# A convolution and attention kernel on eight cores: its first block with two banks for the chunks' features and one more chunk convolved on TensorE

### Which function is being tuned?

```python
# x: (32, 56, 56, 64) float32; kernel: (3, 3, 64); f, g: (64, 8); h: (64, 64)
k = kernel * mask                    # mask is 0 at the centre tap, 1 elsewhere
x = depthwise_conv_same(x, k) + x
B, H, W, C = x.shape                 # N = H * W = 3136 positions
xf = x.reshape(B, N, C)
f = jnp.einsum('bnc,cd->bnd', xf, kernel_f)
g = jnp.einsum('bnc,cd->bnd', xf, kernel_g)
h = jnp.einsum('bnc,cd->bnd', xf, kernel_h)
s = jnp.einsum('bnd,bmd->bnm', g, f)
beta = jax.nn.softmax(s, axis=-1)
o = jnp.einsum('bnm,bmc->bnc', beta, h).reshape(B, H, W, C)
return gamma * o + x
```

### Which lines change?

- The features of the first pair's chunks go to one of two banks by the chunk's parity (`acc_ps[:, c % 2]`) instead of one.
- Chunk 2 is convolved on TensorE like chunk 1 (9 matmuls), in pieces between the first units. VectorE convolves chunks 0 and 3 instead of 0, 3 and 5; GpSimd 4, 5 and 6 instead of 2, 4 and 6.
- ScalarE makes the first 20 of the 24 products for GpSimd instead of all, two after each of the first four exponentials; GpSimd makes the other four itself.
- The products for values of odd chunks and of the last positions ("extra") move from a bank of their own into free columns of the score banks, in units 1, 8, 12 and 16.
- The order of features, turns and units in TensorE's and ScalarE's streams, and of splits and sums in VectorE's, is changed accordingly; features of chunk c + 1 are made right behind the turn of chunk c, and their values are kept one or two exponentials later.
- In the first block the sums of units 18 and later go into PSUM (`acc_ps`) instead of SBUF; the two accumulators in SBUF are joined at unit 18 and added to it at the end.
- VectorE's shift and copy of the second block's queries come at units 16 and 18, and TensorE's sample and turn for them at 17 and 19 instead of 18 and 20.

```diff
@@ -70,16 +70,18 @@
 SLOTS = 10
 TURNED_FIRST = 2
 STACKS = BLOCKS
-PE_CONV = 1
-DVE_CONV = [0, 3, 5]
-POOL_CONV = [2, 4, 6] + list(range(BLOCKS, ALL))
+PE_CONV = [1, 2]
+DVE_CONV = [0, 3]
+POOL_CONV = [4, 5, 6] + list(range(BLOCKS, ALL))
 TAP_SLOTS = 8
-EARLY_PRODUCTS = 12
+PRODUCTS = 20
 WARMING, WARMING_COLS = 3, 336
 UNITS_AHEAD = 2
-EARLY_SUMS = [0, 0, 0, 4, 8, 11, 16]
+EARLY_SUMS = [0, 4, 7, 9, 12, 16, 0]
+FIRST_IN_BANKS = 18
 EXTRA_AT = 14
-FIRST_SAMPLE, FIRST_TURN = 18, 20
+EARLY_EXTRA = {1: 1, 8: 3, 12: 5, 16: 6}
+FIRST_SAMPLE, FIRST_TURN = 17, 19
 ALWAYS = ("denominators", "keep_denominators", "sample", "shift", "invert")
 
 
@@ -155,7 +157,7 @@
             self.begin[a] = d
             for k, m in enumerate(dve_units(a)):
                 if a == 0:
-                    self.dve[a, m] = d + k // 2 + 1 if k < 4 else d + k - 1 + (m > join_at(a))
+                    self.dve[a, m] = m // 2 + 1 if m < 4 else max(m, FIRST_IN_BANKS + 1) - 1 if m >= FIRST_IN_BANKS else m - 1
                 else:
                     self.dve[a, m] = d + max(k, 1) + (a == LAST and m > join_at(a))
             d = self.dve[a, FULL - 1]
...
@@ -236,27 +238,23 @@
         self.acc_ps = ps("acc_ps", [128, 2, 512])
         self.turn_ps = ps("turn_ps", [128, 2, 512])
 
-        self.early_y = self.o_of(0)
-        self.early_made = self.acc_ps[:, 0, :]
-        self.early_h = self.acc_ps[:, 1, :]
 
     def o_of(self, a):
         return self.turn_ps[:, a % 2, :]
 
-    def extra_of(self, B, u):
-
-        if B < BLOCKS:
-            return self.early_h[:, 0:2 * CH].rearrange("p (i n) -> p i n", i=2)
+    def extra_of(self, u):
         return self.s_ps[:, u % 2, :, 448:512]
 
+    def early_y(self, c):
+        return self.o_of(0) if c == PE_CONV[0] else self.early_made(c)
+
+    def early_made(self, c):
+        return self.acc_ps[:, c % 2, :]
+
     def prep_of(self, a):
 
 
         return self.turn_ps[:, (a + 1) % 2, :]
-
-    def made_of(self, a):
-
-        return self.prep_of(a) if a else self.early_made
 
     def den_of(self, a):
 
@@ -274,6 +272,8 @@
 def extra_in(a, m):
 
 
+    if a == 0:
+        return EARLY_EXTRA.get(m)
     B = a + BLOCKS - 1
     return B if m == EXTRA_AT and BLOCKS <= B < ALL and has_extra(B % BLOCKS) else None
 
...
@@ -463,16 +463,17 @@
 
         @block.tensor
         def _(pe):
-            def convolve_tap(k):
+            def convolve_tap(B, k):
 
                 r, c = (TAPS + [(1, 1)])[k]
                 if k == 0:
-                    pe.wait_ge(s[f"x_loaded_{PE_CONV - 1}"], 16)
-                    pe.wait_ge(s[f"x_loaded_{PE_CONV}"], 16)
+                    pe.wait_ge(s[f"x_loaded_{B - 1}"], 16)
+                    pe.wait_ge(s[f"x_loaded_{B}"], 16)
                     pe.wait_ge(s["ident_set"], 2)
+                    after(pe, s["h_kept"], B - 1)
                 pe.wait_ge(s["diag_set"], min(k + 1, len(TAPS)))
-                mm = pe.matmul(mem.early_y[:, 0:BP], mem.diag[:, k, :] if k < len(TAPS) else mem.ident[:, :],
-                               tap_view(mem, PE_CONV, r, c), start=(k == 0), stop=(k == len(TAPS)))
+                mm = pe.matmul(mem.early_y(B)[:, 0:BP], mem.diag[:, k, :] if k < len(TAPS) else mem.ident[:, :],
+                               tap_view(mem, B, r, c), start=(k == 0), stop=(k == len(TAPS)))
                 if k == len(TAPS):
                     mm.then_inc(s["conv_pe"], 1)
 
@@ -483,6 +484,10 @@
                 pe.wait_ge(*y_made(s, B))
                 if B == 0:
                     pe.wait_ge(s["w_loaded"], 16)
+                if B < BLOCKS:
+
+                    after(pe, s["h_kept"], B - 1)
+                    after(pe, s["stacked"], 2 * (B - 1))
                 for t, first in enumerate(feature_tiles(c)):
                     col = B * BP + first
                     cols = FGH if t < NT - 1 else FG
...
@@ -647,44 +652,51 @@
 
                 pe.wait_ge(s["consts_set"], 1)
                 for _ in range(WARMING):
-                    pe.matmul(mem.early_y[0:CH, 0:WARMING_COLS], mem.ones[:, :],
+                    pe.matmul(mem.o_of(0)[0:CH, 0:WARMING_COLS], mem.ones[:, :],
                               mem.ones[:, 0:1].to_broadcast([128, WARMING_COLS]), start=True, stop=True)
 
-                for k in range(5):
-                    convolve_tap(k)
-                features(0, mem.early_made)
-                for k in range(5, len(TAPS)):
-                    convolve_tap(k)
+                taps = iter([(B, k) for B in PE_CONV for k in range(len(TAPS) + 1)])
+
+                def convolve_taps(n):
+                    for B, k in islice(taps, n):
+                        convolve_tap(B, k)
+
+                convolve_taps(6)
+                features(0, mem.early_made(0))
+                convolve_taps(3)
                 turn_features(0, mem.prep_of(0))
-                convolve_tap(len(TAPS))
+                convolve_taps(2)
                 sample(0, mem.prep_of(0))
-                pe.wait_ge(s["h_kept"], 1)
-                features(1, mem.early_made)
-                extra(1)
+                features(1, mem.early_made(1))
                 turn_queries(0, mem.prep_of(0))
                 scores(0)
                 scores(1)
+                convolve_taps(2)
                 pe.wait_ge(s["queries_kept"], 1)
                 turn_features(1, mem.prep_of(0))
-                pe.wait_ge(s["h_kept"], 2)
-                features(2, mem.early_made)
                 scores(2)
+                unit(0)
+                convolve_taps(2)
+                unit(1)
+                convolve_taps(3)
+                unit(2)
+                features(2, mem.early_made(2))
+                unit(3)
+                done = 4
                 for c in range(2, BLOCKS):
 
 
                     early = done
+                    while c > 2 and done < early + UNITS_AHEAD:
+                        unit(done)
+                        done += 1
+                    pe.wait_ge(s["features_kept"], c)
+                    turn_features(c, mem.prep_of(0))
+                    if c + 1 < BLOCKS:
+                        features(c + 1, mem.early_made(c + 1))
                     while done + 3 < tiles_until(c - 1):
                         unit(done)
                         done += 1
-                        if done == early + UNITS_AHEAD:
-                            pe.wait_ge(s["features_kept"], c)
-                            turn_features(c, mem.prep_of(0))
-                            if c + 1 < BLOCKS:
-                                pe.wait_ge(s["h_kept"], c + 1)
-                                features(c + 1, mem.early_made)
-                                if has_extra(c + 1):
-                                    pe.wait_ge(s["extra_kept"], extras_until(c))
-                                    extra(c + 1)
             else:
                 for u in range(3):
                     scores(u)
@@ -775,12 +787,12 @@
                 act.wait_ge(s["features_done"], B + 1)
                 act.copy(mem.h[:, q, begin:begin + NT - 1, :], made_h(made)).then_inc(s["h_kept"], 1)
 
-            def keep_extra(B, u=0):
+            def keep_extra(B, u):
 
                 q, c = divmod(B, BLOCKS)
                 act.wait_ge(s["extra_done"], extras_until(B))
                 act.copy(mem.h[:, q, tiles_until(c - 1) if c % 2 else FULL, :].rearrange("p (i n) -> p i n", i=2),
-                         mem.extra_of(B, u)).then_inc(s["extra_kept"], 1)
+                         mem.extra_of(u)).then_inc(s["extra_kept"], 1)
 
             done = 0
             if first:
@@ -792,29 +804,43 @@
                 for k, (r, c) in enumerate(TAPS):
                     act.activation(mem.diag[:, k, :], mem.ident[:, :], ACT.Copy,
                                    scale=mem.taps[:, 3 * r + c:3 * r + c + 1]).then_inc(s["diag_set"], 1)
-                made, products = 0, len(TAPS) * sum(B < BLOCKS for B in POOL_CONV)
-                while made < EARLY_PRODUCTS:
-                    product(made)
-                    made += 1
-                keep_values(0, mem.early_made)
+                made = 0
+
+                def products(n):
+                    nonlocal made
+                    for _ in range(min(n, PRODUCTS - made)):
+                        product(made)
+                        made += 1
+
+                def keep_y(n):
+                    act.wait_ge(s["conv_pe"], n + 1)
+                    act.copy(mem.y[:, block_cols(PE_CONV[n])], mem.early_y(PE_CONV[n])[:, 0:BP]).then_inc(s["y_by_act"], 1)
+
+                products(4)
+                keep_values(0, mem.early_made(0))
+                products(2)
+                keep_y(0)
+                products(1)
                 keep_features(0, mem.prep_of(0))
-                act.wait_ge(s["conv_pe"], 1)
-                act.copy(mem.y[:, block_cols(PE_CONV)], mem.early_y[:, 0:BP]).then_inc(s["y_by_act"], 1)
+                products(1)
+                keep_values(1, mem.early_made(1))
```

(90 more changed lines are left out.)

### What does the profiler show before the change?

How to read it: one execution, slowest core, us unless ns; L and a number is a source line. 1 busy time by engine, 2 the same in 40 slices (tenths; PEclk the granted TensorE clock), 3 DMA queues, 4 the chain that set the end, 5 groups by cost and what they waited for, 6 DMA issues and landing times.

```text
span 486.1 us, 7325 instructions; the slowest of 8 cores (481.9 to 486.1 us)
## 1 busy us (share of the span) xinstructions
PE 451.1 (93%) x2414; PEld 151.8 (31%) x2414; DVE 378.1 (78%) x511; ACT 340.6 (70%) x456; POOL 327.2 (67%) x249
## 2 busy tenths in 40 slices
PE   6788787999999999999999999999999999999990
PEld 2444432322333223333233333322322322222330
DVE  6744969999978888798997879776867767776673
ACT  6465655577776777777777777787787777787761
POOL 6834599797995989859798243574666746556751
PEclk9757899799999999999999999999999999999997
DMA  8200000002002020020200201010100101000010
GB/s 225 76 2 1 1 1 0 1 1 49 20 12 58 1 48 20 12 57 3 47 21 10 59 20 32 19 29 20 28 22 10 39 1 30 20 15 34 2 38 26
DMA packets 22976, 13.51 MB, mean 28 GB/s; under 512 B 18170, under 2 KB 22676, under 8 KB 22804
## 3 DMA queue, kind: packets, MB, share of 16 engines
q1 hardware_dynamic: 22932, 12.99, 9.9%
HBM read 6.69 MB, written 3.30 MB: 21 GB/s over the span
## 4 chain that ended last, share of the span: by engine, by line
PE 66%; DVE 17%; issue 7%; ACT 5%; DMA 2%; SPq 1%; POOL 0%; DVEq 0%; ACTq 0%; POOLq 0%
PE turn_ps L586 42%; PE s_ps L559 13%; DVE acc_ps L981 8%; ACT p L716 2%; PE turn_ps L599 2%; PE turn_ps L581 2%; PE acc_ps L489 2%; DVE stack L870 2%; DVE y L857 1%; PE turn_ps L489 1%; DMA x<-in_x 1%; PE turn_ps L526 1%; ACT tap_out L738 1%; PE turn_ps L342 1%; DVE acc_ps L921 1%
## 5 line engine op out<-in xcount | busy, mean ns | idle before, releaser
L716 ACT ACTIVATE p<-s_ps 128x896 f32<-128x896 f32 x336 | 292.7, 918 | 98.0 <-PE s_ps L559 97.2
L586 PE MATMUL turn_ps<-p,h 128*64 128x448 f32 x1344 | 297.5, 560 | 0.0
L981 DVE TENSOR_TENSOR acc_ps<-acc_ps,p 128x896 f32<-128x896 f32 x202 | 221.8, 1098 | 42.3 <-ACT p L716 31.3
L1118 POOL TENSOR_TENSOR acc_pool<-acc_pool,p 128x896 f32<-128x896 f32 x57 | 119.3, 2093 | 49.2 <-ACT p L716 48.3
L586 PEld LDWEIGHTS turn_ps<-p,h 128*64 128x64 f32 x1344 | 80.8, 137 | 130.4 <-issue 128.0
L559 PE MATMUL s_ps<-fg 51*128 51x448 bf16 x672 | 100.7, 361 | 6.4 <-ACT p L716 3.7
L1103 POOL TENSOR_TENSOR y<-y,tap_out 128x448 f32<-128x448 f32 x70 | 89.2, 1274 | 25.9 <-ACT tap_out L738 20.1
L559 PEld LDWEIGHTS s_ps<-fg 51*128 51x128 bf16 x672 | 24.6, 93 | 125.5 <-ACT p L716 81.0
L1118 POOL TENSOR_TENSOR acc_pool<-p 128x896 f32<-128x896 f32 x13 | 29.0, 2230 | 36.6 <-ACT p L716 36.6
L1098 POOL TENSOR_SCALAR tap_out<-x,taps 128x448 f32<-128x448 f32 x56 | 45.6, 814 | 0.0
L1125 POOL TENSOR_TENSOR scaled<-o,rden 128x448 f32<-128x448 f32 x13 | 14.9, 1143 | 26.0 <-DMA rden<-rden_hop 26.0
(11 more groups left out here) (97 smaller groups left out, 247.7 us busy)
## 6 DMA issues: line engine op xcount, KB each, us to landing
rden<-rden_hop SPq DMA_DIRECT2D x26, 112.0 KB, 2.8
out<-out_block SPq DMA_DIRECT2D x13, 224.0 KB, 1.9
x<-in_x SPq DMA_DIRECT2D x1, 1682.0 KB, 10.4
x<-in_x SPq DMA_DIRECT2D x6, 232.0 KB, 5.3
fg<-stack SPq DMA_TRANSPOSE x52, 2.4
den_hop<-den SPq DMA_DIRECT2D x26, 1.8 KB
x<-in_x SPq DMA_DIRECT2D x1, 290.0 KB, 3.3
out<-out_block SPq DMA_DIRECT2D x2, 112.0 KB, 1.7
```

What stands on the lines that cost most here:

```text
L586: mm = pe.matmul(mem.o_of(a)[ch, 0:BP], mem.h[:, q, m, ch], mem.p[:, (a * FULL + m) % SLOTS, i, :], start=(m == 0), stop=False)
L716: act.activation(mem.p[:, n % SLOTS, :, :], mem.s_ps[:, u % 2, :, 0:BP], ACT.Exp)\
L981: dve.tensor_tensor(to, before, tile, ALU.add).then_inc(s["dve_sums"], 1)
L1118: pool.tensor_tensor(mem.acc_pool[:, :, :], before, tile, ALU.add).then_inc(s["pool_sums"], 1)
```

### How long did it take before?

| | |
|---|---|
| median of 3 runs | 487.64 us |
| profiled execution, its own time | 487.97 us |
| span in the profile | 486.1 us (cores 481.9 to 486.1) |
| TensorE busy (matmuls) | 451.1 us, 93% |
| VectorE busy | 378.1 us, 78% |
| ScalarE busy | 340.6 us, 70% |
| GpSimd busy | 327.2 us, 67% |
| chain that ended last, by engine | PE 66%, DVE 17%, issue 7%, ACT 5%, DMA 2% |
| granted TensorE clock, first ten of 40 equal slices, in tenths of full speed | 9 7 5 7 8 9 9 7 9 9 |
| granted clock, slices 11 to 39 | 9 in each |

### What did the forecast say?

The prediction took VectorE's holes in TensorE's first block as the limit, TensorE being full behind it. About 7.5 us earlier queries, 1.5 us given back and 0.5 us of clock made net -6.5 us: 481.0 us, range 476.5 to 486.5.

### Faster or slower?

The kernel now needs 2.6% less time.

| | before | after |
|---|---|---|
| median of 4 runs | 487.89 us | 475.64 us (474.72 to 481.27) |
| ratio, 95% interval | | 0.9736 (0.9709 to 0.9763) |
| profiled execution: own time, span | 487.97, 486.1 us | 474.72, 472.6 us |
| cores' spans | 481.9 to 486.1 us | 467.2 to 472.7 us |
| mean granted clock by core | 0.958 to 0.972 | 0.986 to 0.991 |

The kernel is faster by 2.6%, where the prediction had 6.5 us (1.3%) and 476.5 us as its lower end. The two profiled cores are the slowest of their runs, core 1 before and core 0 after. The execution of 481.27 us was in a slower state, its cores 0 to 3 at clocks of 0.969 to 0.972, and the ratio leaves it out.

The account below looks back on a forecast made before the run.

Parts of the forecast that it names:

- VectorE loses 7.4 us of products, so it reaches the queries 7.5 us earlier, and the time falls by as much: First block, VectorE: chunk 5's eight products leave it (8 x 0.92 = 7.4 us), so it reaches the queries about 7.5 us earlier.
- The clock after 80 us may give 0.5 us: TensorE after the hole at 80 us: 0.62 clock for 8 us costs about 3 us; the change may give 0.5 us.
- TensorE gives back 1.5 us for chunk 2's products: First block, TensorE: chunk 2's nine added products take 7.3 us, perhaps half in idle time; about 1.5 us given back.
- Behind the first block TensorE is full and stays so: After the first block: TensorE is full and stays so, so the change only shifts that block's end.
- Two banks let chunk c + 1's values be kept before chunk c is split: First block, later chunks: two banks allow earlier keeping of values, which shortens these chunks' cycle; no size given.
- Chunk 2's split gets later, but three units are then done: First block: chunk 2's split moves from 31.5 to about 41 (an estimate), behind three units and its convolution.
- GpSimd's four products delay the features of chunk 6: First block, slower case: with chunk 2's later split, they delay chunks 5, 6 and 7; about 490 us; slower 0.09.
- a term that the prediction had put at nothing: First block, VectorE: the late sums in PSUM, for which the prediction put down nothing.

### Why was the prediction wrong?

The direction was right, the size was not: 6.5 us were forecast and 12.3 measured (487.89 to 475.64 us), below the range's lower end of 476.5.

**The main cause.** The change lets the first block end 11.0 us earlier (79.5 instead of 90.5 us). In the traces of the slowest cores TensorE waits 5.5 instead of 12.3 us for VectorE between 20 and 92 us and keeps its clock: 3.5 instead of 16.4 us of clock time lost in that stretch. The runs show this for a part of the gain. With three things put back together (eight products on VectorE, the place of VectorE's sums, the order of TensorE's first products) the kernel took 484.12 us, 7.6 us (give or take 2.6) of the 12.9 that the ratio 0.9736 means. About 5 us are carried by what I didn't take back: chunk 2's convolution on TensorE with four units ahead of its turn, ScalarE's 20 products in their new places, GpSimd's share, the late sums in PSUM. How they divide it stays open.

**"VectorE loses 7.4 us of products, so it reaches the queries 7.5 us earlier, and the time falls by as much": mis-sized, and priced in the wrong way.** VectorE copied the queries 8.9 us earlier (74.98 instead of 83.88), more than forecast. But with eight such products alone put back on VectorE, 6.2 us of its time, the kernel took 478.59 us, 3.5 us more by the ratios. So a little over half of that work was on the path; VectorE had waits of its own (4.0 us ahead of the shift of the queries in the kernel after) that took up the rest. The forecast's largest term was nearly twice too large, and what it left out more than made up for it.

**"The clock after 80 us may give 0.5 us": this is the step that failed.** I read 0.53 from 20 to 44 us off the profile and then took it for given. It rose to 0.93. Ahead of it TensorE was busy for 4.00, 4.00 and 3.62 of each 4 us from 8 to 20 us, where it had been busy for 2.42, 3.15 and 2.19: one more product ahead of chunk 0's features and one more ahead of the sample, and ScalarE keeping chunk 0's values behind four products instead of twelve. With only the order of the first products put back the kernel took 477.84 us, 2.7 us more. In that run five cores had clocks of 0.79 to 0.86 from 20 to 44 us and spans of 473.8 to 475.6 us, and the three that kept 0.96 to 0.98 had 470.4 to 471.0, as in the kernel after. In one execution of the kernel before with filled gaps, cores at 0.93 in that stretch were 3.7 us faster than cores at 0.64. The second low stretch, 0.62 from 84 to 92 us, went to 1.00 too, since the hole ahead of it was gone.

A full start is not all of it. In the kernel after, the clock fell as well, to 0.61 from 24 to 28 us. But TensorE was busy all that time, with products of chunk 2 among its work, and the clock was back at 1.00 from 28 us on. In the kernel before with filled gaps the slowest core was busy for 2.62 us of those 4, and its clock was 0.56 from 28 to 44 us. It was low there although it was busy for 15.22 of those 16 us, so the rows don't say what brings the clock back. Chunk 2's products are a rival to the fuller start as the reason why it was back so soon; no run took them away alone.

The page "TensorE: Matmul & The Clock Gate" of the Trainium skill says, in its part on the clock gate, that the clock depends on how busy TensorE has been recently and is half while it is idle or cold. The rows agree: before, it fell behind the thin stretch from 8 to 20 us, to half speed. The question that I left out was what the change does to the gaps ahead of 20 us and between 20 and 44, and not only to those behind 44.

**"TensorE gives back 1.5 us for chunk 2's products": not isolated.** Their busy time was 9.2 us instead of 7.3, and half of 7.3, the share that the prediction itself named, would have been 3.7 and not 1.5. They stand between 16 and 35 us, and from 24 to 36 us TensorE had no gap in the kernel after. What they cost in time, and whether they give any back by the clock, no run shows.

**"Behind the first block TensorE is full and stays so": true of the profiled core before, not of every core.** Core 7 of the same execution copied its first output at 85.3 us, 5.2 us earlier than core 1, and still had a span of 485.5 us:

```profile
101.90 1.76 PE L599 MATMUL turn_ps<-total,ones 128*64 128x448 f32 x4 [3.01 <-DVE stack L897]
```

TensorE's products for the first block's denominators wait for a split that VectorE makes in the second block, behind its sums. VectorE ended the first block's sums on this core only at 92.9 us. The clock from 100 to 110 us was 0.66. With the sums placed as after and seven of VectorE's products left out of the kernel before, five cores had this wait and spans of 482.2 to 484.9 us, and three did not and had 479.6 to 481.3; the kernel took 486.01 us. In the kernel after VectorE ends these sums at 78.3 to 84.4 us on its eight cores, where it was 92.6 to 95.1 before, and no core waits there. By these rows VectorE's late sums cost a core time either at the end of the first block or in the second, and a first block that TensorE ends earlier is worth little unless the sums end earlier too.

**"Two banks let chunk c + 1's values be kept before chunk c is split": false.** With all features in one bank the kernel took 476.04 us, and with the values of chunks 4 to 6 kept as late as before it took 475.71, both the same as the kernel after within their intervals. The code shows why: on TensorE the features of chunk c + 1 stand behind the turn of chunk c, and that turn waits for chunk c's split. Nor was it the bank that held chunk 3's values until 44.41 us in the kernel before: its features were made at 38.83 us, and ScalarE came to them behind its exponential and a product.

**"Chunk 2's split gets later, but three units are then done": right in kind.** It begins at 37.1 instead of 31.6 us, where 41 was forecast, and four units are done by chunk 2's turn instead of two.

**"GpSimd's four products delay the features of chunk 6": right in kind, 1.6 us of waiting**, far from the 9 us by which the gain of 6.5 us would have become a loss to 490 us.

What the place of VectorE's sums is worth: little by itself. Put back in the kernel after it cost 1.4 us, which its interval does not tell from zero; put into the kernel before it made it 0.4% slower, since the splits then stand behind sums and a hole of 2.6 to 2.7 us stands at about 101 us, in the second block, on seven of the eight cores. Only with less work on VectorE too did the kernel before gain, and then 1.7 us.

### What carries over to other kernels?

When TensorE runs at half clock in a stretch, treat that as a term of the sum that the change can turn on or off: look at how full TensorE is ahead of the stretch and in it, before and after, and not only at the waits. Work taken off an engine that waits itself can be worth less than its busy time (here 3.5 of 6.2 us); put that time back alone, and measure. Look at every core of a run when the slowest one is the measure: the cores here parted by their clock and by one wait in the second block. A new order of one engine's queue that gains inside a larger change can lose on its own: the earlier sums made the kernel before 0.4% slower.

### What did the runs show of the hardware?

The clock from 20 to 44 us differs from core to core of one execution of one program: 0.53 to 0.83 in the kernel before, 0.64 to 0.93 with filled gaps, but 0.93 to 0.97 in the kernel after. With filled gaps five of the eight cores had a higher clock there than the same cores in the kernel before (one execution of each), and the kernel's time didn't move (ratio 0.9993).

VectorE's sum of two tiles in SBUF took 1.08 us in some places and 2.02 in others, where the sums into PSUM took 1.10 (four in 4.4 us):

```profile
L942 DVE TENSOR_TENSOR acc_even<-acc_even,p 128x896 f32<-128x896 f32 x10 | 14.3, 1434 | 0.0
...
L948 DVE TENSOR_TENSOR total<-acc_even,p 128x896 f32<-128x896 f32 x1 | 1.3, 1341 | 0.1
```

```profile
L976 DVE TENSOR_TENSOR acc_ps<-acc_ps,p 128x896 f32<-128x896 f32 x4 | 4.4, 1100 | 0.4
```

The first two rows are of before, the last of after. The page "SBUF — State Buffer" of the Trainium skill, in its section on who interferes with whom, says that a VectorE instruction with two inputs in SBUF contends with a GpSimd instruction that reads SBUF, and one with at most one such input (outside its two-port modes) does not. The two kinds of sums agree with that, 1.43 us in the mean against 1.10; no run here took GpSimd away to show it. By these rows four sums in PSUM instead of SBUF save an estimated 1.3 us of VectorE (4 x (1.43 - 1.10)), a term that the prediction had put at nothing.
